# When expert weights are split into high and low parts, in a routed FFN on one core

## The diff under test

SPLIT of block b named the entry that is three after the one that began at block b - 1, that is, the entry whose place had just come free. It now names the entry that begins at block b + 3; where that is three entries after the one in use at block b, so that its place isn't free, the entry is named one block later, as the one that begins at block b + 2. One filling product of 256 columns is added ahead of TensorE's first stage.

```diff
-                  ("lane", 1), ("lane_before", 1)):
+                  ("lane", 1), ("lane_2", 1), ("lane_3", 1)):
...
-    put("lane_before", lane[:, None] - 1)
+    put("lane_2", lane[:, None] + 2)
+    put("lane_3", lane[:, None] + 3)
...
-        junk = sb("junk", [P, 5, E])
-        first_of = sb("first_of", [P, 1])
-        after = sb("after", [P, 2])
+        junk = sb("junk", [P, 8, E])
+        begins = sb("begins", [P, 3])
+        due = sb("due", [P, 4])
...
-                stt(junk[:, 1], blocks_begin[:], const("lane_before"), live_nth[:], ALU.is_equal, ALU.mult, accum_out=first_of[:])
+                for k, later in enumerate(("lane", "lane_2", "lane_3")):
+                    stt(junk[:, 5 + k], blocks_begin[:], const(later), live_nth[:], ALU.is_equal, ALU.mult, accum_out=begins[:, k:k + 1])
...
-                link(ts(after[:, 0:1], first_of[:], float(AHEAD), None, ALU.add))
+                now, in_2, in_3 = (begins[:, k:k + 1] for k in range(3))
+                link(stt(due[:, 0:1], now, 2.0, in_2, ALU.add, ALU.is_equal))
                 nc.vector.tensor_copy(place_i[:], tab[:, ENTRY:ENTRY + 1])
-                link(stt(after[:, 1:2], after[:, 0:1], last_entry, after[:, 0:1], ALU.is_le, ALU.mult))
+                stt(due[:, 1:2], tab[:, ENTRY:ENTRY + 1], 2.5, in_3, ALU.add, ALU.is_gt)
+                link(tt(due[:, 2:3], due[:, 0:1], in_2, ALU.mult))
                 ts(place_i[:], place_i[:], PLACES - 1, None, ALU.bitwise_and)
-                link(stt(tab[:, SPLIT:SPLIT + 1], first_of[:], 0.5, after[:, 1:2], ALU.is_gt, ALU.mult))
+                link(stt(due[:, 3:4], in_3, due[:, 1:2], due[:, 2:3], ALU.mult, ALU.max))
+                link(stt(tab[:, SPLIT:SPLIT + 1], due[:, 3:4], AHEAD + 1.5, due[:, 3:4], ALU.is_gt, ALU.mult))
...
-            def keep_busy(products):
+            def keep_busy(products, columns=512):
...
-                    mm(psR[:], zero[:, 0:P], zero[:, 0:512], start=True, stop=True)
+                    mm(psR[:, 0:columns], zero[:, 0:P], zero[:, 0:columns], start=True, stop=True)
 
             pe.wait_ge(zero_ready, 1)
             keep_busy(2)
+            keep_busy(1, 256)
```

## The computation

```python
y = base + SCALING * lora_out                      # the conditioned projection
scores = sigmoid(y @ gate_w.T) + bias
topk_w, topk_idx = top_k(scores, 4)
topk_w = topk_w / (sum(topk_w) + 1e-20)
cw = sum(one_hot(topk_idx, 16) * topk_w[..., None], axis=1)
g = einsum('th,eih->eti', y, Wg)
u = einsum('th,eih->eti', y, Wu)
zw = silu(g) * u * cw.T[:, :, None]
out = einsum('eti,ehi->th', zw, Wd)
out = out + silu(y @ Sg.T) * (y @ Su.T) @ Sd.T
result = x + out
```

## Where the time went without the edit

| what | value |
|---|---|
| time, median of 3 | 294.13 us (292.78 to 294.87) |
| the profiled execution's own time | 294.81 us |
| its span | 293.0 us |
| TensorE busy | 277.0 us (95%) |
| VectorE busy | 162.5 us (55%) |
| ScalarE busy | 145.1 us (50%) |
| GpSimd busy | 111.9 us (38%) |
| TensorE busy in 140 to 160 us / in 180 to 200 us | 20.00 / 19.00 us |
| splitting weights, low parts (VectorE) | 72 pieces, 45.4 us |
| splitting weights, high parts (ScalarE) | 72 pieces, 39.6 us |

### One profiled run, no edit

The page is one execution under the profiler, slowest core; times in us unless marked ns, Lnnn a source line. Parts: engine busy times, 40 slices in busy tenths (PEclk is TensorE's granted clock), DMA queues, the critical chain, the costliest instruction groups (busy, mean ns, idle before and its releaser), DMA issues.

```text
span 293.0 us, 6122 instructions
## 1 busy us (share of the span) xinstructions
PE 277.0 (95%) x1422; PEld 223.6 (76%) x1423; DVE 162.5 (55%) x360; ACT 145.1 (50%) x297; POOL 111.9 (38%) x90
## 2 busy tenths in 40 slices
PE   6999999999998999999999999989999999999960
PEld 3987888777776887886888888868888888788830
DVE  0893653988986977634534733873656533333410
ACT  3716524323575877546536544864666534343420
POOL 0000000002217157076683854374564565553430
PEclk9999999999999999999999999999999999999995
DMA  7995211104898999898597597597484765756252
GB/s 234 407 371 207 79 38 68 42 2 69 251 360 278 278 342 382 275 297 160 142 325 152 88 312 142 103 274 174 74 138 84 133 107 102 139 111 110 38 74 39
DMA packets 17587, 51.26 MB, mean 175 GB/s; under 512 B 3552, under 2 KB 3552, under 8 KB 17504
## 3 DMA queue, kind: packets, MB, share of 16 engines
q0 software_dynamic: 9824, 22.88, 40.3%
q1 hardware_dynamic: 7136, 25.81, 24.0%
q10 hardware_dynamic: 576, 2.10, 1.8%
HBM read 36.02 MB, written 16.85 MB: 180 GB/s over the span
## 4 chain that ended last, share of the span: by engine, by line
PE 54%; DMA 18%; DVE 9%; issue 8%; ACT 4%; POOL 3%; POOLq 1%; ACTq 0%; DVEq 0%
PE bank L955 15%; PE bank L957 14%; PE bank L956 14%; DMA out_rows<-o_sb,row_i 11%; DMA xg<-y_rows,row_i 5%; PE bank L1043 4%; PE bank L948 3%; ACT w_hi L436 2%; POOL out_rows L1228 2%; DMA xT<-x_t 2%; PE bank L1020 2%; DVE lane_hot L788 2%; PE bank L981 1%; DVE w_lo L654 1%; DVE z_lo L805 1%
## 5 line engine op out<-in xcount | busy, mean ns | idle before, releaser
L1228 POOL DMA_INDIRECT out_rows<-o_sb,row_i x38 | 63.1, 1661 | 69.1 <-ACT o_sb L473 37.6
L955 PE MATMUL bank<-w_hi,x_hi 128*128 (+1 forms) x152 | 63.1, 415 | 0.3 <-issue 0.3
L957 PE MATMUL bank<-w_hi,x_lo 128*128 (+1 forms) x152 | 59.5, 391 | 0.0
L956 PE MATMUL bank<-w_lo,x_hi 128*128 (+1 forms) x152 | 59.4, 390 | 0.0
L654 DVE TENSOR_TENSOR w_lo<-raw,w_hi (+1 forms) x72 | 45.4, 686 | 7.6 <-ACT w_hi L436 6.6
L1211 POOL DMA_INDIRECT xg<-y_rows,row_i x40 | 41.2, 1029 | 22.0 <-DVE row_w L819 7.9
L459 ACT ACTIVATE bcond<-bank 128x256 f32<-128x256 f32 x46 | 17.7, 386 | 54.8 <-PE bank L957 54.7
L473 ACT COPY o_sb<-bank 128x512 f32<-128x512 f32 x46 | 26.9, 584 | 32.8 <-PE bank L957 32.8
L436 ACT CAST w_hi<-raw (+1 forms) x72 | 39.6, 618 | 2.6 <-issue 2.6
L825 DVE SCALAR_TENSOR_TENSOR acond<-bank,row_w,bcond 128x256 f32<-128x256 f32 x38 | 18.4, 484 | 39.8 <-ACT bcond L459 38.8
L805 DVE TENSOR_TENSOR z_lo<-bank,z_hi 128x256 fp32r<-128x256 f32 x46 | 19.4, 421 | 36.7 <-ACT z_hi L463 35.0
(11 more groups left out here) (154 smaller groups left out, 382.0 us busy)
## 6 DMA issues: line engine op xcount, KB each, us to landing
raw<-weights SPq DMA_DIRECT2D x24, 768.0 KB, 7.6
y_rows<-y_sb SPq DMA_DIRECT2D x8, 256.0 KB, 2.0
out_rows<-o_sb POOLq DMA_DIRECT2D x8, 256.0 KB, 7.7
xT<-x_t ACTq DMA_DIRECT2D x3, 512.0 KB, 7.7
xg<-y_rows,row_i POOLq DMA_INDIRECT x40, 4.5
out_rows<-o_sb,row_i POOLq DMA_INDIRECT x38, 5.0
xT<-x_t SPq DMA_DIRECT2D x1, 512.0 KB, 7.3
wcond<-cond_w SPq DMA_DIRECT2D x1, 512.0 KB, 9.4
```

The costliest lines, as they stand in the source:

```text
L955: mm(acc, hi(c), wh(c), start=(c == 0), stop=False)
L956: mm(acc, hi(c), wl(c), start=False, stop=False)
L957: last = mm(acc, lo(c), wh(c), start=False, stop=(c == of - 1))
L1228: pool.indirect_dma_start(out=out, out_offset=bass.IndirectOffsetOnAxis(ap=row_i[:, b:b + 1], axis=0), in_=o_sb[:, b % OUTS], in_offset=No ...
```

## Expected

TensorE was taken to bound the kernel where the change acts. Later split -0.6, longer table +0.5 and filler -0.6 gave -0.7 us on 294.1 us, or 293.4 us, with a range of 291.4 to 295.8 us.

## Measured

Run time went up by 1.6%.

The changed kernel took 300.02 us (median of 6, 297.02 to 302.86) against 294.5 us before (median of 6, 292.78 to 295.82): a ratio of 1.0157 (95% interval 1.0117 to 1.0198), so it is slower. Some executions of any kernel here fall into a slower state, and the ratios and intervals in this text go by the others, so that they are not the quotients of the medians. The profiled execution of the changed kernel took 302.86 us, with a span of 301.0 us; it is the slowest of the six, and one of its waits (2.6 us for a gather at 113 us) stands in none of the profiles of the new rule alone or with its code shifted, so it is left out of the reasoning.

A forecast was written before the change was run, and what follows sets the result against it.

The forecast's parts named there:

- no change as the likeliest outcome: Whole kernel: time within 1% of before, chance 0.80; faster or slower by over 1%, 0.10 each.
- The later split has at most 1.8 us to win: TensorE's waits for z_lo total 1.8 us; two early ones, 0.8 us, should shrink, credited 0.6 us.
- the two neighbouring splits would stay neighbours: Splits for two experts beginning in neighbouring blocks stay adjacent at another step, so the longest z_lo wait, 1.0 us, remains.
- The longer table, 0.5 us: VectorE's chain to the first gather: two more scans at 0.12 us each, two small operations; 0.5 us added at the end.
- The filler, 0.6 us: TensorE's start: half a product, about 0.95 us, brings the first stage's quicker pace earlier; up to 2.2 us, credited 0.6 us.
- the price put on the later loads: Last experts' deferred splits: loads start later, costing only in the rival case; no term in the forecast sum.
- not landed: Rival, last experts: neighbouring splits or missing weights add two or three 1.0 us waits, 297.1 us; over 1% slower: chance 0.10.

## Afterwards

### Why the prediction was wrong

The prediction was 293.4 us, with no change as the likeliest outcome; the kernel took 300.02 us, 1.57% over the kernel before (1.17 to 1.98%), outside the range of 291.4 to 295.8 us.

**The main cause.** Splitting an expert's weights later also makes the load into the freed raw place later: the last load was issued by 191.5 us before and by 215.6 us after. There it meets a jump in VectorE's program. Every four blocks VectorE jumps over the code for the case that the blocks are done, and behind the jump to block 24, at 215 us, it came to a stop: with the new split rule alone (298.36 us, 1.06% over before) VectorE stood for 2.43 us between two operations with no wait between them, TensorE waited 2.40 us for the product behind it and then lost 1.6 us at a granted clock down to 0.50, 4.2 us in one place. In the profile of the changed kernel itself the stop is 2.84 us. It takes two conditions, the late load and the place of the code. With the loads of the last three entries left out, the stop was gone (295.69 us, 0.45% over before); with all loads and 20 or 44 tiny fills at the head of VectorE's program, which only move the code, it was gone too (294.88 and 294.49 us, 0.28% and 0.01% over before, both intervals holding zero); and with the old split rule, 4 fills and a single load held back to 209 us, it appeared (2.10 us; 296.74 us, 1.18% over before).

**That it is the fetch of code** is inferred, but the place of the stop speaks for it. In all five profiles that show the stop it stands ahead of the same place of VectorE's compiled list, counted from 0, or 256 places on: ahead of 1,728 in the changed kernel and with the new rule alone (2 places behind z_lo, the block's first operation, which is at 1,726), ahead of 1,728 in the two runs of the old rule with a load held back (4 behind z_lo, at 1,724), and ahead of 1,984 = 1,728 + 256 with 252 fills at the head of the list (6 behind z_lo, at 1,978). With these fills VectorE stopped in straight code too, for 0.40 us ahead of place 64 and for 2.35 us ahead of place 192 = 1,728 - 6 x 256, while the inputs were loading. By the Trainium skill, "Runtime: NRT & Kernel Launch", section "Instruction fetch mechanics", instructions are fetched in 16 KiB blocks of 256, and a taken branch to a target outside the window of two blocks stops execution until a DMA has brought the target's block. The 256 places agree with the size of a block. The jump itself is not what stopped VectorE: in the changed kernel it starts at 1,625 and lands at 1,724, 4 places ahead of the stop, and the operations up to there ran at once. What came late, by this reading, is the block from 1,728 on. With 20 or 44 fills the jump lands in that block, at 1,744 or 1,768, and VectorE ran on; one 8 KB instruction packet had started 4.2 or 4.8 us ahead of z_lo there, where the new rule alone has none in the 12 us ahead of it. The engines were full there too (105% with 20 fills), so full DMA engines alone don't make the stop. What stays open: the profile doesn't say for which engine a packet was, VectorE, with the new rule alone, went on only 1.4 us after the two packets in its stop had ended, and why the block had not been fetched earlier isn't shown.

**Step by step.**

- "The later split has at most 1.8 us to win", of which 0.6 us were credited: TensorE's waits for z_lo came to 1.8 us in three after the change as before, and to 1.5 us in two with the rule alone; but with the old rule and the filler they were 1.4 us in two as well. So no gain from the later split is shown, and the 0.6 us were not there. That the two neighbouring splits would stay neighbours, and cost 1.0 us at another block, held.
- The longer table, 0.5 us: from the first of its scans to the next z_lo VectorE took 2.21 us with the old table (the kernel before, and with the filler alone) and 2.81 us with the new one (the changed kernel, and without the filler). That is 0.6 us, nearly as estimated, though 0.12 us for a scan was a misreading: the row counts a scan and the reading of its sum as two, and a scan costs 0.16 us (the three on the chain after the change took 0.47 us). That all of it reaches the end is not shown. With the filler, TensorE's transposes for block 1 began at 95.00 us with the old table and, in four profiles, at 95.55 to 96.00 us with the new one; without the filler they began at 96.03 and 95.91 us.
- The filler, 0.6 us: alone it made the kernel 0.27% faster (0.02 to 0.51%), about 0.8 us. The first 45 products of the first stage then took 5.91 us, where 32 had taken 5.92 us.
- The step that failed is the price put on the later loads. The prediction saw that they start later, and took that for a cost only if the weights had "not landed"; for what the loads do to others while in flight the sum has no term, and no rival holds it. The weights did land in time: ScalarE waited for them 0.6 us in all. What the loads did was to fill the DMA engines just when VectorE came to a place in its code where it then stopped, 4.2 us in one place with the new rule alone. Without the stop the time is about what was forecast, 0.0 to 0.3% over before against -0.2%, but partly by luck: the split won nothing and the filler a little more than its credit.

### What to carry to other kernels

When a change moves a transfer, look at what else uses the DMA engines at the new time, and among that at the program's own code: in a kernel with branches, an idle time of an engine that ends with "issue", beside packets on the instruction queue, is a sign of it, and a stop that keeps its place in the compiled list, or moves by 256 places, is a better one. A change of 1 to 2% in such a kernel can hang on where the code lies; shifting one engine's code by a few cheap instructions, or keeping loads away from the jumps, tells whether it does, before the change itself is judged. And a later start of work that is off the critical path is not free: follow what it releases.

### What the runs showed of the hardware that was not expected

- A stop of 1.3 to 2.8 us on the chain, in five profiles, for nothing that a program waits on, with the DMA engines 103 to 104% busy in the two stretches shown. Nearly the same code ran on at once at 68% busy (6 places earlier, in the kernel before), and so did the code 20 places further on at 105%.
- TensorE's clock after an idle time: behind 2.40 us without work, with the new rule alone, the granted clock was 0.86, 0.50 and 0.79 in three stretches of 2 us; behind 1.99 us, with 252 fills, it stayed at 1.00.
- Straight code can run dry too. Fills of one column at the head of VectorE's program, 20 ns each, were stopped for 0.40 us and for 2.35 us while the inputs were loading; one 8 KB instruction packet started in the longer stop, at 7.12 us (VectorE's timeline of the run with 252 fills, up to 10 us). Four instructions stand ahead of the fills, so the 61st is at place 64 and the 189th at 192:

```profile
1.36 1.20 DVE L611 MEMSET junk<- 128x1 f32 x60
2.95 1.95 DVE L611 MEMSET junk<- 128x1 f32 x68 [0.40 <-issue]
4.88 1.72 DVE L611 MEMSET rank<- 128x1 f32 x60
8.95 1.10 DVE L611 MEMSET rank<- 128x1 f32 x38 [2.35 <-issue]
```
